# The first group's four up products in a row, over four PSUM banks, in an attention and mixture-of-experts kernel

**Profile.** How to read it: one execution, slowest core, us unless ns; L and a number is a source line. 1 busy time by engine, 2 the same in 40 slices (tenths; PEclk the granted TensorE clock), 3 DMA queues, 4 the chain that set the end, 5 groups by cost and what they waited for, 6 DMA issues and landing times.

```text
span 210.6 us, 3532 instructions
## 1 busy us (share of the span) xinstructions
PE 193.5 (92%) x1116; PEld 162.3 (77%) x1116; DVE 172.9 (82%) x468; ACT 96.4 (46%) x199; POOL 114.4 (54%) x147
## 2 busy tenths in 40 slices
PE   7878799877998999999999999999995998999995
PEld 7745466556785679899888798998884998988894
DVE  6699999899989999999979999959699853833721
ACT  3474454350553583820637757305445254446600
POOL 6886887885268997643049976540356420009000
PEclk9999999999799999999999999999999699999999
DMA  6999411020013000000340000002000000100011
GB/s 171 355 378 316 131 12 65 2 74 6 0 19 129 27 0 3 0 3 25 88 138 0 0 0 0 0 25 75 2 0 3 0 0 26 49 29 0 0 53 50
DMA packets 10014, 11.86 MB, mean 56 GB/s; under 512 B 1168, under 2 KB 8464, under 8 KB 10000
## 3 DMA queue, kind: packets, MB, share of 16 engines
q1 hardware_dynamic: 9728, 11.43, 17.3%
q10 hardware_dynamic: 272, 0.26, 0.4%
HBM read 9.59 MB, written 2.10 MB: 55 GB/s over the span
## 4 chain that ended last, share of the span: by engine, by line
PE 45%; DVE 38%; issue 6%; ACT 4%; POOL 3%; DMA 2%; ACTq 0%; DVEq 0%
DVE z L778 10%; DVE z L761 7%; PE m_ps L291 7%; PE m_ps L293 6%; PE m_ps L292 6%; PE y_ps L317 6%; DVE z L768 5%; DVE hw L883 5%; ACT xn L563 4%; DVE st L711 3%; PE y_ps L318 3%; PE ob_ps L348 2%; DVE x_sb L798 2%; DMA x_sb<-x 2%; PE tr_ps L412 2%
## 5 line engine op out<-in xcount | busy, mean ns | idle before, releaser
L317 PE MATMUL y_ps<-kv,toep 128*128 128x320 f32 x128 | 46.7, 447 | 6.4 <-DVE z L768 5.9
L778 DVE TENSOR_TENSOR z<-z 128x512 f32<-128x512 f32 x64 | 44.6, 702 | 0.1
L1043 POOL TENSOR_TENSOR z<-z 128x128 f32<-128x128 f32 x32 | 16.9, 529 | 47.3 <-DVE z L778 47.3
L1036 POOL TENSOR_TENSOR kv<-kx 128x512 f32<-128x512 f32 x32 | 34.1, 1068 | 0.0
L590 ACT CAST hh<-hw 128x512 fp32r<-128x512 f32 x32 | 19.6, 630 | 29.2 <-DVE hw L883 29.1
L1054 POOL TENSOR_TENSOR hl<-hw,hh 128x512 fp32r<-128x512 f32 x16 | 21.7, 1372 | 19.7 <-ACT hh L590 19.7
L761 DVE TENSOR_TENSOR z<-y_ps,qx 128x320 f32<-128x320 f32 x64 | 30.8, 482 | 1.8 <-PE y_ps L318 1.6
L318 PEld LDWEIGHTS y_ps<-kv,toep 128*128 128x128 f32 x128 | 24.3, 190 | 10.2
L317 PEld LDWEIGHTS y_ps<-kv,toep 128*128 128x128 f32 x128 | 20.8, 189 | 11.9 <-issue 6.1
L883 DVE TENSOR_TENSOR hw<-hg,ob_ps 128x512 f32<-128x512 f32 x32 | 21.2, 681 | 9.7 <-PE ob_ps L348 9.4
L318 PE MATMUL y_ps<-kv,toep 128*128 128x160 f32 x128 | 27.8, 299 | 0.0
(11 more groups left out here) (133 smaller groups left out, 421.8 us busy)
## 6 DMA issues: line engine op xcount, KB each, us to landing
kx<-k SPq DMA_DIRECT2D x8, 384.0 KB, 3.4
toep<-ssm SPq DMA_DIRECT2D x4, 512.0 KB, 8.9
out<-x_sb SPq DMA_DIRECT2D x16, 128.0 KB, 1.7
x_sb<-x SPq DMA_DIRECT2D x3, 512.0 KB, 7.7
hw<-w SPq DMA_DIRECT2D x2, 512.0 KB, 12.2
pick<-w SPq DMA_DIRECT2D x1, 512.0 KB, 8.4
x_sb<-w SPq DMA_DIRECT2D x1, 512.0 KB, 5.3
x_sb<-x ACTq DMA_DIRECT2D x1, 256.0 KB, 3.2
```

Source lines behind the costliest of these rows:

```text
L317: nc.tensor.matmul(yp[:, 0:2 * n], toep[:, h, 0:P], k, start=True, stop=False)
L778: nc.vector.tensor_tensor(zz[:, :, 0:n], zz[:, :, 0:n], zz[:, :, n:2 * n], ALU.add).then_inc((fold1, fold2)[k], 1)
L1036: nc.gpsimd.tensor_tensor(dst, near, far, ALU.mult).then_inc(kv_ok, 1)
```

**Old kernel.**

- time, median of 3 runs: 212.51 us (212.37 to 212.91)
- the profiled execution: 212.28 us, span 210.6 us
- busy: TensorE (PE) / VectorE (DVE): 193.5 us (92%) / 172.9 us (82%)
- busy: ScalarE (ACT) / GpSimd (POOL): 96.4 us (46%) / 114.4 us (54%)
- chain that ended last: PE 45%, DVE 38%, issue 6%, ACT 4%, POOL 3%, DMA 2%

**Task.**

```python
...
# x: (16, 128, 256); ctx: (16, 128, 256); 16 heads of 8 channels, length 256
k_ = v_ = ctx.reshape(B, H, 8, L);  q_ = layernorm(x).reshape(B, H, 8, L)
kv = einsum('bhil,bhjl->bijhl', k_, v_)
y = irfft(rfft(kv, n=2 * L) * rfft(ssm_kernel, n=2 * L), n=2 * L)[..., :L]   # causal convolution
out = einsum('bijhl,bhil->bjhl', y + kv * D, q_)
x = x + out
...
t = layernorm(x).reshape(-1, 256)
raw = softmax(t @ w_gate)                       # 8 experts
topk_w, topk_idx = top_k(raw, 2); topk_w = softmax(topk_w)
combine = sum(one_hot(topk_idx, 8) * topk_w[..., None], axis=1)
for e in range(8):
    h = gelu(t @ W1[e] + b1[e])
    acc = acc + combine[:, e:e + 1] * (h @ W2[e] + b2[e])
x = x + acc
...
```

**Modification.** In the first group alone, the first four up products are written to four banks (the two of `m1_ps`, then the two of `ob_ps`) and stand in a row. Of the first of them, the four matmuls that need only the high part of the normed rows stand ahead of the logits, the other two behind. The step `convolve(1, 4)` comes behind all four; the two spreads of this group wait for gelus 3 and 4, which free their banks. On ScalarE gelu 3 follows the copy of the gates. Two of the four `weight_low` pieces stand later on TensorE and ScalarE.

```diff
--- before.py
+++ after.py
@@ -139,6 +139,7 @@
 
         down_ps = m1_ps + ob_ps
         last_ps = y_ps + tr_ps
+        up_ps = m1_ps + ob_ps
 
         def chunks(t):
             return bass.AP(tensor=t, offset=0, ap=[[CHUNKS * TOK, P], [TOK, CHUNKS], [1, TOK]])
@@ -318,15 +319,32 @@
                     nc.tensor.matmul(yp[:, n:2 * n], toep[:, h, P:2 * P], k[:, 0:n],
                                      start=False, stop=True).then_inc(y_ok, 1)
 
-            def up(n, e):
-
-                if e >= 2:
+            def up(n, e, first=False):
+
+                banks = up_ps if first else m1_ps
+                if first:
+                    pass
+                elif e >= 2:
                     pe.wait_ge(gelu_ok, n * E + e - 1)
                 else:
                     after(pe, out_ok, (n - 1) * GB + e + 1)
                 for c in range(NC):
-                    t = product(m1_ps[e % 2][:], ((w1h[:, c, e, :], w1l[:, c, e, :]), (xh[:, c, :], xl[:, c, :])),
+                    t = product(banks[e % len(banks)][:], ((w1h[:, c, e, :], w1l[:, c, e, :]), (xh[:, c, :], xl[:, c, :])),
                                 c == 0, c == NC - 1)
+                t.then_inc(m1_ok, 1)
+
+            def up_high():
+
+                pe.wait_ge(wl_ok, CHUNKS)
+                pe.wait_ge(xh_ok, NC)
+                for c in range(NC):
+                    nc.tensor.matmul(m1_ps[0][:], w1h[:, c, 0, :], xh[:, c, :], start=c == 0, stop=False)
+                    nc.tensor.matmul(m1_ps[0][:], w1l[:, c, 0, :], xh[:, c, :], start=False, stop=False)
+
+            def up_low():
+
+                for c in range(NC):
+                    t = nc.tensor.matmul(m1_ps[0][:], w1h[:, c, 0, :], xl[:, c, :], start=False, stop=c == NC - 1)
                 t.then_inc(m1_ok, 1)
 
             def combine_T(n):
@@ -438,27 +456,28 @@
                 convolve(0, 6, True)
                 weight_low(1)
                 convolve(0, 7, True)
-                weight_low(2)
                 inputs_T(1)
                 convolve(1, 0)
                 attention_T(0, True)
+                weight_low(2)
+                convolve(1, 1)
                 weight_low(3)
-                convolve(1, 1)
                 convolve(1, 2)
                 normed_T(0)
                 convolve(1, 3)
                 pe.wait_ge(high_ok, PARTS)
                 pe.wait_ge(low_ok, 1)
+                up_high()
                 logits(0, range(GB))
-                pe.wait_ge(wl_ok, CHUNKS)
-                up(0, 0)
-                up(0, 1)
+                up_low()
+                for e in range(1, 4):
+                    up(0, e, first=True)
                 convolve(1, 4)
-                up(0, 2)
                 combine_T(0)
-                up(0, 3)
                 pe.wait_ge(pick_ok, 1)
+                pe.wait_ge(gelu_ok, 3)
                 spread(0, 0)
+                pe.wait_ge(gelu_ok, 4)
                 spread(0, 1)
                 convolve(1, 5)
 
@@ -576,12 +595,14 @@
                     act.wait_ge(x2T_ps, g * NC + c + 1)
                     nc.scalar.copy(xh[:, c, :], tr_ps[c][:]).then_inc(xh_ok, 1)
 
-            def gelu(n, e):
+            def gelu(n, e, first=False):
+
+                banks = up_ps if first else m1_ps
 
                 act.wait_ge(m1_ok, n * E + e + 1)
                 if e >= RING:
                     act.wait_ge(hw_ok, n * E + e - RING + 1)
-                nc.scalar.activation(hg[:, e % RING, :], m1_ps[e % 2][:], ACT.Gelu,
+                nc.scalar.activation(hg[:, e % RING, :], banks[e % len(banks)][:], ACT.Gelu,
                                      bias=b1_sb[:, e:e + 1], scale=1.0).then_inc(gelu_ok, 1)
 
             def high(n, e):
@@ -627,24 +648,25 @@
                                  (b2r[:], b2_sb[:])):
                     nc.scalar.copy(dst, src).then_inc(high_ok, 1)
                 square(0, 7)
-                for j in range(3):
+                for j in range(2):
                     weight_low(j)
                     square(1, j)
+                square(1, 2)
                 inputs(1, 0)
                 inputs(1, 1)
                 square(1, 3)
+                weight_low(2)
+                square(1, 4)
                 weight_low(3)
-                square(1, 4)
                 square(1, 5)
                 normed(0)
                 square(1, 6)
                 router(0)
-                gelu(0, 0)
-                gelu(0, 1)
-                gelu(0, 2)
+                for e in range(3):
+                    gelu(0, e, first=True)
                 combine(0)
+                gelu(0, 3, first=True)
                 square(1, 7)
-                gelu(0, 3)
                 high(0, 0)
                 high(0, 1)
```

**After the run.** New time over old: 1.006, so slower.

The changed kernel took 213.93 us (median of 8, 212.26 to 214.97) against 212.31 us for the kernel before, ratio 1.006 (95% interval 1.0032 to 1.0089). It is slower, and above the range of the prediction, which ended at 213.2.

What follows compares the result with a forecast made beforehand. The prediction took TensorE and VectorE as both nearly full where the change acts. It put 0.5 to 0.6 us gained against 0.6 given back, about 0.1 us in all, giving 212.4 us, range 211.8 to 213.2.

Steps and rivals of the forecast that it cites:

- Starting the first product there fills most of that idle time and should keep the clock at its higher level: TensorE ahead of the logits, 0.36 us busy of 1.50: an early first product fills the idle time and avoids granted clock 0.50.
- strongest rival: Clock falls during the row of products: `convolve(1, 4)` 1.4 us later, VectorE waits about 0.9, 213.4 us; slower by over 0.3%: 0.16.
- the convolution step would be about as early as before, and the next one 1 to 2 us earlier: TensorE behind the four products: `convolve(1, 4)` about as early as before, spreads and `convolve(1, 5)` 1 to 2 us earlier.
- the two moved low-part pieces change nothing: The two low-part pieces go where TensorE waits for VectorE anyway, and move nothing.
- VectorE's waits of 0.16 and 0.37 us would go: VectorE's waits before the first weighting and for `convolve(1, 5)` go; it reaches the next fold about 0.6 us earlier.
- the gain would be lost at the next fold: VectorE's next fold cannot run beside a GpSimd operation, waits 0.7 us and ends at about 63.26, as before.
- The forecast's sum: Whole kernel: 0.5 to 0.6 us gained, 0.6 given back, stated as about 0.1 us in all, so 212.4 us.

**Why the prediction was wrong.**

The change was forecast to make no difference to speak of (212.4 us); the changed kernel took 213.93 us, against 212.31 us before (ratio 1.006). The main cause: in part of the executions TensorE's clock falls to its lower level (granted clock 0.50, the 1.2 GHz level) during the row of four up products, and since the change put the fourth convolution step behind all four of them, VectorE then stands idle for that step, 1.28 us in the trace of such an execution. That execution took 213.24 us, and the two traced ones without the fall 212.26 and 211.9 us. So 1.0 to 1.3 us of the loss is traced, less than the 1.6 us between the medians. How many executions have the fall in the row is not shown: 10 of the 18 on record have a mean clock under 0.99, and in the one of them that was traced the clock fell twice, in the row and at 164 us, where the two other traces have a fall as well.

The step that failed is "Starting the first product there fills most of that idle time and should keep the clock at its higher level". The first half is right: TensorE was busy 1.38 us of the 1.50 ahead of the logits, before 0.36. The second half holds in some executions only. Of three traces of the changed kernel two had a granted clock of 1.00 through the row, and one had 0.50 from 51.7 to 55.0 us, although TensorE had been busy 1.37 us of the 1.50 there as well. So filling that stretch did not settle it; what does is open. The forecast had this fall as its strongest rival, with 213.4 us and 0.9 us of waiting; the traced one took 213.24 us and 1.28 us. So the rival's mechanism and nearly its size were right. The wait came out longer as the step had about 0.2 us to spare, where the rival's 1.4 us of delay and 0.9 us of waiting leave it 0.5. The weight given to the rival was too small: a clock that stays up was made the likeliest case for every execution.

That both the clock and the order of the step are needed is shown by two comparisons. The order: with the convolution step put back between the second and the third product, and all else as changed, the loss was gone: 212.34 us, ratio 0.9992 (0.997 to 1.0015). The clock: in the traces of one and the same changed kernel, VectorE waited 1.28 us for the step where the clock fell in the row, and not at all where it stayed up. The times of all executions agree: the changed kernel's median is 212.6 us at a mean granted clock of 0.99 or over, and 214.5 us under it, while the kernel before has 212.7 and 212.4. With the first product whole behind the logits, so that the idle time is back, the trace had the fall, all four executions took 213.8 to 215.3 us (ratio 1.010), and VectorE idled 2.11 us; but about 0.7 us of that, by an estimate from four more matmuls of 0.23 us ahead of the step and 0.2 us to spare, comes from the order alone.

Why the kernel before could stand the same fall is to be read from its own trace, in which the clock was at 0.50 from 51.6 to 55 us as well. Its timeline, the convolution step on TensorE, the end of the router on VectorE and VectorE's first use of the step:

```profile
55.51 0.70 PE L317 MATMUL y_ps<-kv,toep 128*128 128x320 f32 x2
...
56.89 0.22 DVE L870 TENSOR_TENSOR comb<-comb,combh 128x64 f32<-128x64 f32 x1
...
57.03 0.48 DVE L761 TENSOR_TENSOR z<-y_ps,qx 128x320 f32<-128x320 f32 x1
```

Two products stood ahead of the step, at half speed for the most part, and it was still in time: VectorE shows no idle time, as the router kept it busy until 57.03. The change put two more products, 12 matmuls, ahead of the step. Four matmuls of the first product now stand in the stretch that was idle; that leaves eight more behind the logits, about 1.8 us at 0.23 us each. With the clock up there was just enough left (start at 55.27, use at 56.60, no wait); with the clock down there was not.

Point by point for the rest. That the convolution step would be about as early as before, and the next one 1 to 2 us earlier, was right with the clock up: 55.27 after 55.51, and 59.09 after 60.83, in a trace that lies 0.44 us ahead. That the two moved low-part pieces change nothing is shown for them alone: moved in the kernel before, 212.6 us, ratio 0.9993 (0.997 to 1.0015). Whether they add to the loss together with the row is open: with them put back and the row kept, the kernel took 212.66 us (0.9983 to 1.0049), and four of its ten executions, at a mean clock of 0.984 or under, took 213.6 to 214.3 us. That VectorE's waits of 0.16 and 0.37 us would go was right. That the gain would be lost at the next fold was right: it was 0.7 us, and the 512-column fold, SBUF to SBUF, took 1.38 us in place of 0.68, as a GpSimd operation that began 0.46 us before it was still under way. The fold ended 1.34 us ahead of the next weighting (62.81 and 64.15), as before the change (63.26 and 64.62, 1.36 us). The forecast's sum took 0.1 us off all the same, though 0.5 to 0.6 gained and 0.6 given back make nothing. In an execution without the fall the change brings nothing (212.26 us, before 212.28), and with the fall it costs. The Trainium skill, GPSIMD Engine Reference, section Key points, says that GpSimd shares its SBUF interfaces with VectorE and contends with instructions that have two SBUF inputs; the fold is one, and its 1.38 us agrees.

Still open is why the executions at a mean clock of 0.975 to 0.976 (214.46 us and over) lose over 1 us more than the traced one with the fall, and those at 0.983 to 0.984 (213.8 to 214.2 us) 0.6 to 1 us more: none of them was traced.

**What to carry to other kernels.**

Before work is moved in front of a step, read how much slack that step has at the lower clock, not at the clock of the trace at hand: here two more products fitted at full speed with no wait, and cost a wait of 1.28 us when the clock fell. A trace is one execution; where the mean clock differs between executions, put the times beside the clocks before believing that trace. The mean alone is not enough: with the first product behind the logits, an execution at 0.992 took 213.92 us, as its one fall lay in the row, and the changed kernel took 212.26 us at 0.992 with its one fall at 163 us. And a wait taken from VectorE is only worth something if the next two-input SBUF operation doesn't run into GpSimd; here all of 0.7 us was lost there.

**What the runs showed of the hardware.**

The same kernel on the same inputs had its clock fall in the row of products in one trace and not in two others; the kernel with the pieces put back had no fall at all in its trace (1.00 throughout), and other executions of it had means of 0.976 to 0.992. All three traces with the stretch ahead of the logits idle (the kernel before, the same with the pieces moved, and the changed one with the first product behind the logits) have a fall at the start of the up products; of the five with four matmuls in that stretch, one has. So those matmuls seem to make the fall rarer, which eight traces can't prove, and they did not end it. The Trainium skill, TensorE: Matmul & The Clock Gate, Part 1, says that the activity monitor runs free of the kernel's start, so that the same kernel shows another number of slow matmuls from run to run; these traces agree, and here the fall goes with 1.0 to 1.3 us of 213.
